# Two layers of attention and feed-forward: the transposed causal mask of the first attention moves from TensorE to VectorE, and the steps around it are put in another order

## The edit

The transposed scores get no mask by matmul any more: the four identity matmuls of `scores_T` are gone, and the two others start their accumulation themselves. Instead VectorE takes the minimum of the scores in PSUM with a tile that is 1e30 where a key is allowed and -1e30 where it isn't (`causal`), in two steps of two heads, and `exps` waits for each step. The second up projection is cut in two halves around `scores_T` of the second group; down projections 2, 3, 4 and 5 come earlier in TensorE's order; `gate_tanh(b, 1)` on ScalarE comes behind `exps(b, 1)`; and VectorE takes `hidden(b, 1)` behind the second group's minima and the statistics.

```diff
--- before.py
+++ after.py
@@ -103,7 +103,7 @@
         w2_h, w2_l = sa("w2_h", [P, NJ, D], F32R), sa("w2_l", [P, NJ, D], F32R)
         w2_a = sa("w2_a", [P, NJ * D])
         hadamard_r = sa("hadamard_r", [P, P], F32R)
-        ident_b, tri_add, tri_addT = sa("ident_b", [P, P], BF16), sa("tri_add", [P, 2, P], BF16), sa("tri_addT", [P, 2, P], BF16)
+        ident_b, tri_add, tri_cap = sa("ident_b", [P, P], BF16), sa("tri_add", [P, 2, P], BF16), sa("tri_cap", [P, P])
         q_row, k_rows = sa("q_row", [P, 1]), sa("k_rows", [P, NG, T])
         cosT_sb, sinT_sb, norm_w = sa("cosT_sb", [P, H1]), sa("sinT_sb", [P, H1]), sa("norm_w", [P, 2])
         st0, mv0, ve0, rs0 = sa("st0", [P, TT, 6]), sa("mv0", [P, TT, 2]), sa("ve0", [P, TT]), sa("rs0", [P, TT])
@@ -198,7 +198,7 @@
         xT0_ps, q0_ps, k0_ps, v0_ps, s0_ps, nmaxT_ps, sT0_ps, y0_ps, yT0_ps, o0_ps, up_ps, down_ps = (sem(n) for n in (
             "xT0_ps", "q0_ps", "k0_ps", "v0_ps", "s0_ps", "nmaxT_ps", "sT0_ps", "y0_ps", "yT0_ps", "o0_ps", "up_ps",
             "down_ps"))
-        yt0_sb, yq0_ps = sem("yt0_sb"), sem("yq0_ps")
+        yt0_sb, yq0_ps, causal0 = sem("yt0_sb"), sem("yq0_ps"), sem("causal0")
         xT1_ps, lgT_ps, lg_ps, pos_ps = (sem(n) for n in ("xT1_ps", "lgT_ps", "lg_ps", "pos_ps"))
 
         xT0h_sb, qA_sb, kA_sb, qB_sb, v0_sb, exp0, yT0h_sb, th0_sb, hidh_sb = (sem(n) for n in (
@@ -400,15 +400,18 @@
                         last = pe.transpose(o[:, k, t * P:(t + 1) * P], xn0[:, t, k * P:(k + 1) * P], ident[:])
                 last.then_inc(xT0_ps, 1)
 
+            def up_half(b, j, g):
+
+                o = banks[UP_BANK[j]][:, g * T:(g + 1) * T]
+                wh, wl = ((w1_h, w1_l), (w3_h, w3_l))[g]
+                for k in range(KD):
+                    last = three(o, wh[:, k, j * P:(j + 1) * P], wl[:, k, j * P:(j + 1) * P],
+                                 xT0h[:, k, :], xT0l[:, k, :], k == 0, k == KD - 1)
+                return last
+
             def up(b, j):
-
-                n = UP_BANK[j]
-                o = banks[n][:, :].rearrange("p (g t) -> p g t", g=2)
-                for g, (wh, wl) in enumerate(((w1_h, w1_l), (w3_h, w3_l))):
-                    for k in range(KD):
-                        last = three(o[:, g, :], wh[:, k, j * P:(j + 1) * P], wl[:, k, j * P:(j + 1) * P],
-                                     xT0h[:, k, :], xT0l[:, k, :], k == 0, k == KD - 1)
-                last.then_inc(up_ps, 1)
+                up_half(b, j, 0)
+                up_half(b, j, 1).then_inc(up_ps, 1)
 
             def scores(b, g):
 
@@ -437,14 +440,11 @@
 
                 pe.wait_ge(qB_sb, 4 * b + g + 1)
                 for h in range(GH):
-                    pe.matmul(six[:, h, 0:T], ident_b[:], tri_addT[:].rearrange("p c k -> p (c k)"),
-                              start=True, stop=False, skip_group_check=True)
+                    r = slice(h * VW, (h + 1) * VW)
+                    pe.matmul(six[:, h, P:3 * P], kA[r, g, 0:P], qB[r, g, :], start=True, stop=True, skip_group_check=True)
                 for h in range(GH):
                     r = slice(h * VW, (h + 1) * VW)
-                    pe.matmul(six[:, h, P:3 * P], kA[r, g, 0:P], qB[r, g, :], start=False, stop=True, skip_group_check=True)
-                for h in range(GH):
-                    r = slice(h * VW, (h + 1) * VW)
-                    last = pe.matmul(six[:, h, 0:P], kA[r, g, P:T], qB[r, g, P:T], start=False, stop=True,
+                    last = pe.matmul(six[:, h, 0:P], kA[r, g, P:T], qB[r, g, P:T], start=True, stop=True,
                                      skip_group_check=True)
                 last.then_inc(sT0_ps, 1)
 
@@ -591,8 +591,9 @@
                 heads_back(b, 0)
                 maxima_T(b, 1)
                 after(pe, sgf_sb, b)
-                up(b, 1)
+                up_half(b, 1, 0)
                 scores_T(b, 1)
+                up_half(b, 1, 1).then_inc(up_ps, 1)
                 pe.wait_ge(hid_sb, 8 * b + 1)
                 up(b, 2)
                 if first:
@@ -622,6 +623,7 @@
                     norm_T1(t, banks[1][:, :])
                 pe.wait_ge(hid_sb, 8 * b + 4)
                 up(b, 4)
+                down(b, 2)
                 scores(b, 3)
                 mix(b, 2, par)
                 if not first:
@@ -630,22 +632,21 @@
                 up(b, 5)
                 heads_back(b, 2)
                 maxima_T(b, 3)
-                down(b, 2)
+                down(b, 3)
                 scores_T(b, 3)
                 if not first:
                     logits(t, banks[1][:, :])
-                down(b, 3)
                 pe.wait_ge(hid_sb, 8 * b + 6)
                 up(b, 6)
+                down(b, 4)
                 mix(b, 3, par)
-                down(b, 4)
                 after(pe, rth_sb, b)
                 up(b, 7)
                 heads_back(b, 3)
+                down(b, 5)
                 pe.wait_ge(hid_sb, 8 * b + 7)
                 if not final:
                     norm_T0(b + 1)
-                down(b, 5)
                 down(b, 6)
                 pe.wait_ge(hid_sb, 8 * b + 8)
                 if not final:
@@ -923,9 +924,9 @@
                                ACT.Identity, bias=q_row[:, 0:1], scale=float(E0) ** -0.5).then_inc(qA_sb, 1)
 
             def exps(b, g):
-                act.wait_ge(sT0_ps, 4 * b + g + 1)
                 after(act, y0_ps, 4 * b + g - 1)
                 for h in (0, 2):
+                    act.wait_ge(causal0, 8 * b + 2 * g + h // 2 + 1)
                     last = act.activation(pT0[:, g % 2, h:h + 2, :], six[:, h:h + 2, 0:3 * P], ACT.Exp)
                 last.then_inc(exp0, 1)
 
@@ -994,9 +995,9 @@
                     ffn_hi(3, w3_h)
                 heads_T(b, 0)
                 gate_tanh(b, 0)
-                gate_tanh(b, 1)
                 hidden_hi(b, 0)
                 exps(b, 1)
+                gate_tanh(b, 1)
                 hidden_hi(b, 1)
                 gate_tanh(b, 2)
                 if first:
@@ -1274,6 +1275,14 @@
                 after(dve, sT0_ps, 4 * b + g - 3)
                 dve.tensor_tensor(out=qB[:, g, :].rearrange("p (t q) -> p t q", t=TT), in0=six[:, 0:TT, 3 * P:4 * P],
                                   in1=qA[:, g, :].rearrange("p (t q) -> p t q", t=TT), op=ALU.add).then_inc(qB_sb, 1)
+
+            def causal(b, g):
+
+                dve.wait_ge(sT0_ps, 4 * b + g + 1)
+                for h in (0, 2):
+                    s = six[:, h:h + 2, 0:T].rearrange("p h (c q) -> p h c q", c=2)
+                    dve.tensor_tensor(out=s, in0=s, in1=tri_cap[:].unsqueeze(1).unsqueeze(1).to_broadcast([P, 2, 2, P]),
+                                      op=ALU.min).then_inc(causal0, 1)
 
             def hidden(b, j):
                 n = UP_BANK[j]
@@ -1413,8 +1422,10 @@
                 keys(b, 1)
                 if not first:
                     out_T(t)
+                    causal(b, 0)
                     gate_s(t, banks[0][:, :])
                 if first:
+                    causal(b, 0)
                     ffn_lo(2, w1_l, w1_h)
                     ffn_lo(3, w3_l, w3_h)
                 maxima(b, 1)
@@ -1424,10 +1435,11 @@
                 hidden(b, 0)
                 heads_out(b, 0)
                 beside(2)
+                causal(b, 1)
+                beside(3)
+                if not first:
+                    stats(t, st1, mv1, ve1, st1_sb, mv1_sb, ve1_sb, b)
                 hidden(b, 1)
-                beside(3)
-                if not first:
-                    stats(t, st1, mv1, ve1, st1_sb, mv1_sb, ve1_sb, b)
                 hidden(b, 2)
                 beside(4, 5)
                 if first:
@@ -1437,6 +1449,7 @@
                 maxima(b, 2)
                 queries_max(b, 2)
                 hidden(b, 3)
+                causal(b, 2)
                 heads_out(b, 1)
                 if not final:
                     stats(b + 1, st0, mv0, ve0, st0_sb, mv0_sb, ve0_sb)
@@ -1448,6 +1461,7 @@
                 maxima(b, 3)
                 queries_max(b, 3)
                 hidden(b, 5)
+                causal(b, 3)
                 heads_out(b, 2)
                 if not first:
                     router(t, 0)
@@ -1468,8 +1482,7 @@
             dve.wait_ge(consts_loaded, 16 * N_CONST)
             dve.tensor_copy(ident_b[:], ident[:])
             dve.tensor_copy(tri_add[:], tri_add32[:].unsqueeze(1).to_broadcast([P, 2, P]))
-            dve.tensor_scalar(out=tri_addT[:], in0=tri_mul[:].unsqueeze(1).to_broadcast([P, 2, P]), scalar1=1.0,
-                              scalar2=1e30, op0=ALU.subtract, op1=ALU.mult)
+            dve.tensor_scalar(out=tri_cap[:], in0=tri_mul[:], scalar1=0.5, scalar2=2e30, op0=ALU.subtract, op1=ALU.mult)
             dve.tensor_copy(hadamard_r[:], hadamard[:])
             dve.tensor_tensor(out=strict_b[:], in0=tri_mul[:], in1=ident[:], op=ALU.subtract)
             dve.memset(ones_b[:], 1.0)
```

(3 more changed lines are left out.)

## What the kernel has to compute

```python
# x: 8 x 256 x 256
xn = layernorm(x)
# first attention, 16 heads of 16
q, k, v = split_heads(xn @ W_qkv)
attn = q @ k.T / 4 + alibi + causal_mask          # 256 x 256 per head
y = softmax(attn) @ v
s = y @ W_o
# feed-forward beside it: 1024 hidden units
h = fwht(silu(xn @ W1.T) * (xn @ W3.T))
g = silu(h @ W2.T)
x = x + s * g
xn = layernorm(x)
# second layer: attention with 16 heads of 128, and a mixture of 16 experts, top 4
s = attention2(xn); g = silu(experts(xn))
return x + s * g
```

## The kernel as it stood

| | us |
|---|---|
| time, median of 3 (lowest, highest) | 1357.23 (1355.95, 1358.26) |
| the profiled execution's own time | 1350.79 |
| its span in the trace | 1349.0 |
| TensorE busy over the span | 1246.4 (92%) |
| VectorE busy over the span | 846.6 (63%) |
| ScalarE busy over the span | 597.3 (44%) |
| batch at 229 to 277 us: TensorE / VectorE / ScalarE / GpSimd busy | 46.31 / 32.32 / 17.80 / 16.32 |
| granted clock there, and mean over the run | 1.00, 0.983 |

### Its profile

One profiled execution on the slowest core, in us unless ns is written; L12 is line 12 of the kernel. 1 busy time (PEld: TensorE's weight loads), 2 busy tenths in 40 slices (PEclk: granted clock), 3 DMA queues, 4 the chain that ended last, 5 costly groups with the idle time before them and its releaser, 6 DMA issues.

```text
span 1349.0 us, 26201 instructions
## 1 busy us (share of the span) xinstructions
PE 1246.4 (92%) x9326; PEld 1089.8 (81%) x9326; DVE 846.6 (63%) x1733; ACT 597.3 (44%) x1351; POOL 472.8 (35%) x488
## 2 busy tenths in 40 slices
PE   5699989989998799999978898999999999999996
PEld 4588878878887677777768888899989999898995
DVE  5647657657666734434447777776766666676685
ACT  3333423423333245555534444445454555555542
POOL 0112332332342400000058787544443444334452
PEclk9799989999998999999999999999999999999999
DMA  5754324324104933333231211100000000000001
GB/s 205 292 188 153 125 84 153 127 82 159 38 32 147 348 112 108 105 102 109 88 117 54 81 52 48 48 1 33 1 33 1 0 32 1 2 1 1 1 25 39
DMA packets 63673, 112.25 MB, mean 83 GB/s; under 512 B 6977, under 2 KB 36033, under 8 KB 62017
## 3 DMA queue, kind: packets, MB, share of 16 engines
q1 hardware_dynamic: 57408, 93.79, 19.8%
q0 software_dynamic: 6144, 16.79, 3.7%
HBM read 49.86 MB, written 60.69 MB: 82 GB/s over the span
## 4 chain that ended last, share of the span: by engine, by line
PE 82%; DVE 8%; issue 4%; ACT 3%; DMA 1%; POOL 1%; SPq 0%; ACTq 0%; DVEq 0%; POOLq 0%
PE bank L703 7%; PE six L720 6%; PE six L817 5%; PE bank L779 4%; PE bank L781 4%; PE bank L780 4%; PE bank L390 4%; PE bank L391 3%; PE bank L392 3%; PE bank L854 2%; PE bank L852 2%; PE bank L853 2%; PE bank L791 2%; PE bank L792 2%; PE bank L793 2%
## 5 line engine op out<-in xcount | busy, mean ns | idle before, releaser
L1799 POOL TENSOR_TENSOR rstd<-msq,half_pow 128x8 f32<-128x8 f32 x64 | 105.4, 1647 | 159.9 <-DVE msq L1610 159.5
L1128 ACT ACTIVATE pT<-six,rstd 128x256 f32<-128x256 f32 x128 | 61.1, 477 | 216.0 <-PE six L818 216.0
L1811 POOL TENSOR_TENSOR pT<-pT,tri_mul 128x512 f32<-128x512 f32 x64 | 84.3, 1316 | 132.4 <-ACT pT L1174 132.4
L1736 POOL TENSOR_TENSOR hid_l<-hid,hid_h 128x256 fp32r<-128x256 f32 x64 | 48.0, 750 | 232.6 <-ACT hid_h L950 232.6
L1212 DVE TENSOR_TENSOR yT1l<-six,yT1h 128x512 fp32r<-128x512 f32 x64 | 44.3, 692 | 135.2 <-ACT yT1h L1179 135.2
L1603 DVE TENSOR_TENSOR sq<-xs 128x512 f32<-128x512 f32 x128 | 102.7, 802 | 21.5 <-ACT xs L1147 21.4
L779 PE MATMUL bank<-bw_h,xT1h 128*128 128x512 f32 x256 | 106.1, 415 | 6.0 <-issue 6.0
L703 PE MATMUL bank<-experts,xT 128*128 x316 | 109.4, 469 | 0.8 <-ACT xT L1072 0.8
L781 PE MATMUL bank<-bw_l,xT1h 128*128 128x512 f32 x256 | 100.4, 392 | 0.0
L780 PE MATMUL bank<-bw_h,xT1l 128*128 128x512 f32 x256 | 100.1, 391 | 0.0
L817 PE MATMUL six<-qT,kT 128*128 128x256 f32 x256 | 79.5, 393 | 19.3 <-issue 15.4
(11 more groups left out here) (282 smaller groups left out, 3960.2 us busy)
## 6 DMA issues: line engine op xcount, KB each, us to landing
cells_scratch<-zeros SPq DMA_DIRECT2D x8, 4352.0 KB, 14.9
xg<-cells_scratch SPq DMA_DIRECT2D x79, 128.0 KB, 2.0
cells_scratch<-y SPq DMA_DIRECT2D x79, 128.0 KB, 1.7
experts<-pack_experts_dram SPq DMA_DIRECT2D x16, 608.0 KB, 12.1
raw<-pack_attn_dram SPq DMA_DIRECT2D x8, 1024.0 KB, 5.0
raw<-pack_w_dram SPq DMA_DIRECT2D x2, 1024.0 KB, 4.8
xT_scratch<-xT1h_c SPq DMA_DIRECT2D x8, 256.0 KB, 2.0
xT_scratch<-xT1l_c SPq DMA_DIRECT2D x8, 256.0 KB, 2.6
```

The lines of the kernel that those rows point to most:

```text
L1799: pool.tensor_tensor(out=rstd[:, r, :], in0=msq[:, r, :], in1=half_pow[:], op=ALU.pow).then_inc(rstd_sb, 1)
```

## Measured

Slower: a run takes 1.8% more time than it did.

The kernel after took 1380.58 us (1377.21 to 1381.95, 8 runs), the kernel before, run beside it, 1357.13 us (1353.37 to 1358.41, 8 runs). The ratio is 1.0175, 95% interval 1.016 to 1.0189: 23.5 us slower. The two profiled executions lie further apart, 1349.0 and 1377.1 us of span, because the one of before was some 6 us under its median; so the traces are used here for where the time goes and the medians for how much it is.

What follows compares the result with a forecast made beforehand. TensorE was taken as busy over nine tenths of the time with VectorE right behind it; -0.54 + 1.0 + 0.65 + 0.4 = +1.5 us a batch over seven batches gave about +9 us: 1366 us, range 1351 to 1375.

Steps and rivals of the forecast that it cites:

- VectorE sits right behind TensorE: First attention, second head group: maxima ended at 254.29 us, transposes needing them began at 254.46, so slack is 0.17 us.
- 8.6 us stretch: VectorE's time from the queries at 245.71 us to the maxima's end, said to be nearly without a gap.
- The sum of a batch: Each first-attention batch, about 48 us: -0.54 + 1.0 + 0.65 + 0.4 = +1.5 us.
- start to the second group's maxima: First group of a batch: the removed mask matmuls' 0.54 us on TensorE is won whole.
- fourth group to the batch's end: Batch's end: first minimum and handovers add 0.9 us to the router chain, masks take 0.54 us off: 0.4 us more.
- The second term: Queries to next maxima: minima add 1.4 us on VectorE, about 0.4 us of a wait absorbed, so 1 us longer.
- The third term: Next stretch: more idle time, but one more pair of minima and a down projection, so 0.65 us longer.
- Down projections moved ahead of the batch's end: Batch's end: moving them ahead of the router chain only turns work into idle time there; no size of its own.
- The sum over the batches: Eight first-attention batches: +1.5 us over seven, the last a little cheaper, next to nothing in the first, about +9 us.
- The strongest other way: VectorE's some 16 us idle per batch takes the minima; 0.54 us counts in 32 groups, 17 us: 1340 us; faster 0.20.

## Looking back

### Why the direction was right and the size wrong

The prediction was 1366 us, slower by 9 us, and 1351 to 1375 us as its range. The kernel took 1380.58 us, 23.5 us slower.

**The main cause of the outcome.** Two causes of about equal weight. First, TensorE's loop over the batches was moved in the instruction stream by the sixteen mask matmuls taken out ahead of it, and at each of its two turns TensorE then waited a second time, 2.4 us, for its own instructions. With nothing changed in the kernel after but sixteen idle-time matmuls put ahead of the loop, it took 1368.16 us, 1.0101 of the kernel before and no longer 1.0175: 10 us by the ratios, 12.4 us by the medians. Second, each undisturbed batch takes 49.35 us where it took 47.85, since VectorE's stretch between the second group's queries and the next maxima is longer, and TensorE, for which those maxima were ready 0.17 us early, now waits 1.71 us. That is 1.5 us in each of five of the six middle batches and 0.5 in the first of them, 8.0 us in the traces. Most of it comes with the new order: with the order alone and the mask left on TensorE a batch took 49.28 us, with the minimum alone in the old order 48.34.

**VectorE sits right behind TensorE, so the minima go on the path.** Right for the kernel as changed. It was read from one pair of rows: maxima ended at 254.29 us and were needed at 254.46. After the change TensorE waits for them 1.71 us in an undisturbed batch. Without the minima, and so with no mask on the transposed scores at all, the undisturbed batch takes 47.46 us and the kernel 1360.67: in the new order the minima cost 1.9 us a batch and 20 us in all. But VectorE's 8.6 us stretch was called nearly without a gap, and it held a wait of 0.91 us for ScalarE's tanh and one of 0.42 us for GpSimd. In the old order the minima went into these waits for the most part.

**The sum of a batch, +1.5 us.** Right as a sum, 49.35 against 47.85, but by luck in part, since two terms missed by about 0.4 us in opposite directions:

| stretch | forecast | measured |
|---|---|---|
| start to the second group's maxima | -0.54 | -0.54 |
| second to third group | +1.0 | +1.42 |
| third to fourth group | +0.65 | +0.30 |
| fourth group to the batch's end | +0.4 | +0.32 |

The second term was laid to the minima, 1.4 us less 0.4 us of a wait that they absorb, and the moves of the tanh and the hidden step of the second up projection were taken to cost nothing. With the minimum alone, in the old order, the stretch grew by 0.37 us only; with the order alone by 0.64; with both by 1.42. In the new order the waits stayed, 0.83 us for the tanh and 0.44 for GpSimd: ScalarE waited 1.02 us for the later hidden step and only then took the next tanh, and GpSimd took `rs` behind its own part of that same hidden step. Behind the wait for `rs` `normalise` now ran beside a GpSimd step and took 1.16 us for its two halves, where before no GpSimd step ran beside it and it took 0.73. By the Trainium skill, page "GPSIMD Engine Reference", section "Specifications", GpSimd's interfaces to SBUF are shared with VectorE and the two contend in some kinds of VectorE instruction. The trace agrees as far as it goes: the second half of the slow pair runs beside a GpSimd subtraction (158.78 us) that reads two SBUF tiles, and took 0.83 us; the first half and the halves of all fast pairs, with at most 0.3 us beside a GpSimd step, took 0.41. All four kernels with both the minima and the new order show it, and the four others don't; no run here took the overlap away alone.

The third term came out smaller than forecast. In the new order that stretch is 9.23 us without any minima and 9.26 with them, so the minima cost nothing there: the 0.8 us of the down projection less the 0.54 us of the masks is all.

**Down projections moved ahead of the batch's end only turn work into idle time there.** At the end itself that was right: with the order alone it stayed at 9.19 us. But it leaves out what the new order costs where its steps now stand, of which the sum had a part of its 0.65 us. With the order alone, mask on TensorE as before, a batch takes 49.28 us, 1.43 over before; with the minimum alone, in the old order, 48.34, only 0.5 over. In the first of these kernels the stretch from the third group to the fourth grew by 0.79 us, and the down projection that now stands in it holds TensorE for 0.8 us. The other 0.64 us lies in the stretch before: there the tanh and the hidden step of the second up projection come later in the new order, and TensorE waited 0.41 us for maxima that come later; that these two moves are the reason is read from the trace and was not tried alone. So the steady loss belongs to the order more than to the mask: in the new order, mask matmuls and minima cost the same, 1.8 and 1.9 us over having neither.

**The sum over the batches: seven times about 1.5 us, next to nothing in the first, +9 us.** This is the step that failed. It took every batch as an undisturbed one, and 8 us of 18.2 in the six middle batches are that. It had no term for the loop turns, although the trace of before shows them: batches of 53.11 and 51.56 us among batches of 47.85, with waits on "issue" of 2.84 and 2.38 us. Taking instructions out ahead of a loop moves where the loop lies. In the kernel after the turns cost 7.5 and 9.0 us over a batch, with sixteen matmuls put ahead of the loop again 3.5 and 3.9. With them the time is 1368.16 us, 2 us from the forecast and inside its range. The first batch was mis-sized too: from its first maxima on it took 57.16 us where it took 53.65, 3.5 us more.

**The granted clock.** It had no term either. In the kernel after the granted clock fell to half, the 1.2 GHz level, behind TensorE's waits at a batch's end (1.6 to 1.7, 0.53 and 0.44 us) at 131.9, 183.1, 288.9 and 346.9 us, and not behind the same waits at 237 to 240 us. The batches with such a fall and no loop turn took 50.78 and 50.60 us and the one without 49.35. By the Trainium skill, page "TensorE: Matmul & The Clock Gate", section "What's actually happening", a gate on TensorE's clock goes by how busy the engine has been recently, with 1.2 GHz as its idle state. The trace agrees in that the falls stand behind waits; it also has one set of the same waits with no fall. How much it costs is only partly settled. With that idle time filled by ten matmuls a batch inside the loop, and both waits at the turns kept, the kernel took 1375.68 us, ratio 1.0152 against 1.0175, about 3 us less, and the two intervals overlap; batches 2 and 6 took 49.39 us each there, but batch 4 had a fall elsewhere, 50.80. With a single wait at each turn, filling showed no gain: 1369.24 us filled (ratio 1.0096), 1368.16 unfilled (1.0101), though the filled kernel also has its ten matmuls in the first batch, whose last stretch is 1.1 us longer. So the falls behind the batch's end cost about 3 us by the first pair of kernels, which is not clear of the noise, and nothing by the second.

**The strongest other way, 1340 us.** It asked that VectorE's 16 us of idle time per batch take up the minima. In the new order they did not fit: the idle time lies in waits for TensorE, ScalarE and GpSimd, and most of it stayed (VectorE's wait for the second group's queries is 1.10 us in both traces). Even with no minima at all the kernel took 1360.67 us, though it too waits twice at each turn; without the second waits it would take about 1350 us, an estimate from the 10 us that the sixteen matmuls took off the kernel after.

What stays open is what makes the first batch 3.5 us longer. From its first maxima on it took 53.65 us before, 57.16 after, 56.35 with the minimum alone, 56.17 with the order alone and 53.54 in the new order with no transposed mask at all. So in the new order the mask matmuls cost it 2.6 us and the minima 3.6. The granted clock is at half for 20.5 us of it in the kernel after and for 13.7 before; how much of the 3.5 us that makes was not tried. Nor was the minimum in the old order with sixteen matmuls put ahead of the loop, which would tell what the minimum costs by itself without the second waits.

### What to carry to other kernels

Where one engine is 0.17 us behind the one that sets the pace, its idle share says nothing: add the new steps to its stretch between two handovers, and compare with what the other engine does meanwhile. Work that fills a wait must stay in it; a projection taken out of a wait of the batch's end and put where TensorE runs without a gap costs its full length (0.79 us for a projection of 0.8). And look at how long the batches are in which a loop turns, before and after: if a turn is longer, try the same kernel with a few harmless instructions ahead of the loop before you blame the algorithm.

### What the runs showed of the hardware

- A turn of TensorE's loop (two batches, 924 to 956 matmuls) costs 2.3 to 2.9 us of waiting for instructions when it waits once, and 4.5 to 5.4 us when it waits twice: 3.5 to 5.3 us against 6.8 to 9.0 us over an undisturbed batch, the slower clock included. Sixteen matmuls more or less ahead of the loop decide it. Near the start of each wait a packet of 16.4 KB starts on the instruction queue, and a turn with a second wait has one packet more, in all eight kernels. That the loop's first instructions then lie in two packets is the likely reading; no run shows where the instructions lie.
- A minimum of 128x512 on VectorE, read from PSUM and written to it in place, took 693 ns, as long as a subtraction of that size that reads PSUM and writes to SBUF (692 ns).
- Four matmuls of 256 columns in bf16 held TensorE's stream for 0.54 us at full clock, and taking them out of the first group shortened the batch's first stretch by just that (20.44 to 19.90 us).
